# Pre-norm linear attention and mixture-of-experts block on eight cores: key products of the first half in two pairs of tiles, and one transposition of the FFN moved ahead of a half chunk

## The chip, the cores and the metric

The kernel runs on the 8 cores of one Trainium2 chip. Each core takes half of one of four sequences (512 of its 1024 tokens) for its output, and computes the keys of all 1024 tokens. The cores don't exchange anything. The metric is the device time of the slowest core in microseconds (us), median of three runs.

## What is computed

```python
x = L0_attn_x                                  # 4 x 1024 x 256, float32
x = x + attention(layernorm(x), Wq, bq, Wk, bk, Wv, bv, Wo, bo, ln_g, ln_b)
x = x + ffn(layernorm(x), gate_w, bias_e, up_w, down_w, shared_up, shared_down)

# attention, 16 heads of 16:
q = softmax(x @ Wq.T + bq, over the 16 channels of a head)
k = softmax(x @ Wk.T + bk, over the tokens of the sequence)
state = k.T @ v  per head;  out = layernorm(q @ state) * ln_g + ln_b;  out @ Wo.T + bo

# ffn: relu(x @ up.T)**2 @ down.T for 4 shared and 16 routed chunks of 128 hidden
# channels; a router picks 4 of 16 experts for each token, with weights
```

`layernorm(x)` is (x - mean) / sqrt(var + 1e-5) without gain. Everything is float32; the products that need it are made of three passes over operands split into a high and a low part (`w_hi`·`a_hi`, `w_lo`·`a_hi`, `w_hi`·`a_lo`).

## The kernel before, in words

Each engine has its own instruction list, written out by hand, and the lists wait for one another on semaphores. An engine runs its list strictly in order, so an instruction that waits holds up all that stands behind it. The five lists are SyncE (`sync`, DMA issues), TensorE (`tensor`), ScalarE (`scalar`, ACT), VectorE (`vector`, DVE) and GpSimd (`gpsimd`, POOL).

**Input.** SyncE issues, in this order: tiles 0 and 1 of `x_tok`, tiles 2 and 3, the key weights `raw_k`, tiles 4 and 5, tiles 6 and 7, the query weights `raw_q`, and then the rest. A tile is 128 tokens by 256 channels; tiles 0 to 3 are the core's own half ("first half"), 4 to 7 the other.

**Normalising.** For each of the groups x0 (tiles 0, 1), x1 (tiles 2, 3) and x2 (tiles 4 to 7) VectorE takes statistics (`x_stats`, L873, and `ln_var`, L835 and L838), ScalarE a logarithm and an exponential (`ln_root`, L633 and L635), VectorE a correction (`ln_norm`, L855 to L862) and then `(x - mean) * root` into `xn` (`apply`, L866; tiles 1 and 7 are made by ScalarE in `x_apply`, L658). In the list before, VectorE takes the statistics of x0 and of x1, and only then corrects x0.

**First half.** TensorE first runs 16 products of a constant (`warm`, L295), 3 more once x0 has its variance, 5 more once x1 has its own. They have no result that is used. `x_turn(0)` (L302) transposes the four tiles of `xn` into two banks, one for each half of the channels; ScalarE copies each bank to `xT_hi` (`x_high`, L664) and VectorE makes `xT_lo` from the difference (`x_low`, L880). `key(0)` (L312) makes the keys of all 512 tokens in 12 products of 512 columns: four of `w_hi` with `xT_hi`, four of `w_lo` with `xT_hi`, four of `w_hi` with `xT_lo`. `w_hi` of the keys is ScalarE's copy of `raw_k` (L753), `w_lo` is GpSimd's difference (L1153). Then follow `query(0)` (L341), `x_turn(1)`, `query(1)` and `key(1)`.

**FFN, first chunks.** The normalised tokens `fn` of the second layernorm (they lie in `q_tok`) are again made in two pairs of tiles; pair 0 gives the tokens of half 0. `f_turn(j)` (L455) transposes pair j, ScalarE makes `f_hi` (`f_high`, L697), VectorE `f_lo` (`f_low`, L980). The first EARLY = 4 chunks are multiplied half by half: `up_by_half(0, ...)` for the tokens of half 0, then `up_by_half(1, ...)` (L506, six products of 256 columns for one half chunk). `gate(j)` (L468) makes the router's logits of a pair, `x1_turn` (L478) transposes the residual. After this all chunks run over all 512 tokens (L506 up, L541 and L552 down).

Of the kernel before, what the change touches and what calls it, by code (L numbers as in the profile page):

```python
# [14 lines left out]
F32 = mybir.dt.float32  # L15
F32R = mybir.dt.float32r
ALU = mybir.AluOpType
ACT = mybir.ActivationFunctionType
# [3 lines left out]
P = 128  # L22
# [13 lines left out]
EARLY = 4  # L36
# [12 lines left out]
def layer_kernel(nc, x, weights, rows, columns, identity, masks, out):  # L49
# [16 lines left out]
    with ExitStack() as ctx:  # L66
# [224 lines left out]
        def _(pe):  # L291
            def warm(n, at):

                for _ in range(n):
                    pe.matmul(bank[:, at, 0:P], ones_c[:], ones_c[:], start=True, stop=True)  # L295

            def x_turn(h):
# [8 lines left out]
            def key_pass(h, c, w, a):  # L306

                for k in range(KC):
                    pe.wait_ge(xT_lo_done if a is xT_lo else xT_hi_done, h * KC + k + 1)
                    at = K_W + k * C + c * P  # L310
                    first, last = w is w_hi and a is xT_hi and k == 0, a is xT_lo and k == KC - 1
                    mm = pe.matmul(bank[:, K_BANK[h][c], :], w[:, at:at + P], a[:, k, h * TOK:(h + 1) * TOK],  # L312
                                   start=first, stop=last)
                if last:
                    mm.then_inc(k_full, 1)

            def key(h):
                pe.wait_ge(k_w_hi, 1)
                if h == 0:

                    for c in range(KC):
                        key_pass(h, c, w_hi, xT_hi)
                    pe.wait_ge(k_w_lo, 1)
                    for c in range(KC):
                        key_pass(h, c, w_lo, xT_hi)
                    for c in range(KC):
                        key_pass(h, c, w_hi, xT_lo)
                else:
                    for c in range(KC):
                        key_pass(h, c, w_hi, xT_hi)  # L330
                        key_pass(h, c, w_lo, xT_hi)
                        key_pass(h, c, w_hi, xT_lo)

            def tokens_by_weights(dst, a_hi, a_lo, t, w_at, first, lo_ready=None):

# [221 lines left out]
            pe.wait_ge(ones_set, 1)  # L557
            warm(16, 7)
            pe.wait_ge(var_ready, LN_ORDER["x0"] + 1)
            warm(3, 7)  # L560
            pe.wait_ge(var_ready, LN_ORDER["x1"] + 1)
            warm(5, 7)
            pe.wait_ge(ident_in, 16)
            x_turn(0)
            key(0)
            query(0)
            x_turn(1)
            query(1)
            key(1)
            prepare_wo()  # L570
            e_turn(0)
            x_by_e(0, 0)
# [26 lines left out]
            warm(2, WARM_BANK)  # L599
            up_by_half(0, range(1))  # L600
            gate(0)
            up_by_half(0, range(1, EARLY))
            f_turn(1)
            for c in range(KC):
                x1_turn(1, c)
            up_by_half(1, range(1))
# [19 lines left out]
        def _(act):  # L626
# [34 lines left out]
            def x_high(h):  # L661
                for c in range(KC):
                    act.wait_ge(xT_full, h * KC + c + 1)
                    a.activation(xT_hi[:, c, h * TOK:(h + 1) * TOK], bank[:, XT_BANK[h][c], :], ACT.Copy).then_inc(  # L664
                        xT_hi_done, 1)

            def k_exponent(c):
# [90 lines left out]
            act.wait_ge(norm_ready, 3)  # L758
            x_apply(7)
            x_high(1)  # L760
            act.wait_ge(o_in, 16)
            act.wait_ge(columns_in, 16)
            for k in range(KC):
# [54 lines left out]
        def _(dve):  # L818
# [28 lines left out]
            def ln_norm(name):  # L847

                lo, hi = LN_GROUPS[name]
                dve.wait_ge(root_ready, LN_ORDER[name] + 1)  # L850
                dve.wait_ge(dve_step, halved[name])
                r = root[:, :, lo:hi]
                for n in range(hi - lo):
                    one = slice(n, n + 1)
                    last = v.tensor_scalar(r[:, 2, one], r[:, 1, one], r[:, 1, one], r[:, 3, one], ALU.mult, ALU.mult)  # L855
# [12 lines left out]
            def x_stats(name):  # L868
                lo, hi = LN_GROUPS[name]
                for t in range(lo, hi):  # L870
                    if t % 2 == 0:
                        dve.wait_ge(x_in[t // 2], 16)
                    last = v.bn_stats(stats[:, t, :], x_tok[:, t, :])  # L873
                then(last)

            def x_low(h):
                for c in range(KC):
# [270 lines left out]
        def _(pool):  # L1148
# [24 lines left out]
            pool.wait_ge(ones_set, 1)  # L1173
            for k in range(KC):
# [80 lines left out]
```

## Time and profile before

| | us |
|---|---|
| Median of three runs (lowest, highest) | 110.19 (109.64, 110.93) |
| The profiled execution, its own time | 110.27 |
| Its span on the slowest core (core 3) | 108.5 |
| Spans of the eight cores, 0 to 7 | 107.4, 107.2, 107.4, 108.5, 108.3, 107.9, 108.0, 107.8 |
| TensorE busy in that span | 102.9 (95%) |
| VectorE, ScalarE, GpSimd busy | 78.0, 52.7, 36.5 |

The span runs from a core's first instruction to its last; 1.8 us of the execution's time lie outside it. The granted TensorE clock is 0.996 to 1.000 on every core.

### The profile page before, as it was taken

Reading aid. Unit: us, or ns where it says so; the run is one execution under the profiler, and the core shown is the slowest. Engines: PE = TensorE matmul, PEld = TensorE weight load, DVE = VectorE, ACT = ScalarE, POOL = GpSimd, SP = SyncE. Lnnn points to the kernel's source line nnn. Section 1 sums busy time; section 2 is a strip of 40 time slices with the busy share of each in tenths; the row PEclk is TensorE's granted clock in tenths of the full one; section 3 lists DMA queues with packets and bytes.
Section 4 is the critical chain, followed back from the end, with each engine's and each line's share of the span. In section 5 each row is a group of like instructions: output and inputs, shape, how many; then the busy total and the mean of one; then the engine's idle time right before and its main releaser. Section 6 shows DMA issues by size and latency. Waiting matters only on the chain.

```text
span 108.5 us, 1762 instructions; the slowest of 8 cores (107.2 to 108.5 us)
## 1 busy us (share of the span) xinstructions
PE 102.9 (95%) x606; PEld 89.3 (82%) x606; DVE 78.0 (72%) x204; ACT 52.7 (49%) x115; POOL 36.5 (34%) x35
## 2 busy tenths in 40 slices
PE   6988899999999999999999999999999999999990
PEld 6985689879999899797988788888888888888880
DVE  0459998897946788942687259999977777777481
ACT  4124628769654457645882957456444422222200
POOL 0002471459695400039000084775764400000000
PEclk9999999999999999999999999999999999999999
DMA  2899899500600500003720069979456000000005
GB/s 70 184 258 172 155 320 379 224 0 0 193 3 12 187 0 0 0 0 86 211 95 0 12 116 186 329 218 307 207 121 266 0 0 0 0 6 0 0 0 193
DMA packets 4216, 12.24 MB, mean 113 GB/s; under 512 B 608, under 2 KB 1120, under 8 KB 3824
## 3 DMA queue, kind: packets, MB, share of 16 engines
q1 hardware_dynamic: 4064, 12.06, 38.6%
q8 instruction: 5, 0.08, 0.3%
q10 hardware_dynamic: 144, 0.07, 0.2%
q14 instruction: 3, 0.02, 0.1%
HBM read 11.57 MB, written 0.56 MB: 112 GB/s over the span
## 4 chain that ended last, share of the span: by engine, by line
PE 86%; DMA 5%; DVE 3%; ACT 2%; issue 1%; SPq 0%; DVEq 0%
PE bank L506 27%; PE bank L541 23%; PE bank L384 7%; PE bank L312 5%; DMA x_tok<-x 5%; PE bank L443 3%; PE bank L341 3%; PE bank L552 3%; PE bank L295 2%; PE bank L431 2%; PE bank L495 2%; PE bank L468 1%; PE bank L302 1%; PE bank L376 1%; ACT f_hi L697 1%; PE bank L397 1%
## 5 line engine op out<-in xcount | busy, mean ns | idle before, releaser
L1158 POOL TENSOR_TENSOR w_lo<-raw_f,w_hi 128x512 fp32r<-128x512 f32 x20 | 25.7, 1292 | 34.6 <-ACT w_hi L686 21.9
L717 ACT ACTIVATE xT_hi<-bank 128x512 fp32r<-128x512 f32 x20 | 12.0, 599 | 22.4 <-DVE bank L1054 22.2
L1061 DVE TENSOR_TENSOR xT_lo<-bank,xT_hi 128x512 fp32r<-128x512 f32 x20 | 13.5, 681 | 3.9 <-ACT xT_hi L717 3.8
L506 PE MATMUL bank<-f_hi,w_hi 128*128 128x512 f32 (+1 forms) x48 | 13.5, 363 | 0.5 <-ACT f_hi L697 0.5
L506 PE MATMUL bank<-f_lo,w_hi 128*128 128x512 f32 (+1 forms) x48 | 13.3, 358 | 0.0
L506 PE MATMUL bank<-f_hi,w_lo 128*128 128x512 f32 (+1 forms) x48 | 13.1, 353 | 0.0
L686 ACT ACTIVATE w_hi<-raw_f 128x512 fp32r<-128x512 f32 x20 | 12.3, 626 | 0.0
L295 PE MATMUL bank<-ones_c 128*128 128x128 f32 x70 | 10.5, 311 | 1.4 <-DVE eps_c L1065 1.1
L1054 DVE SCALAR_TENSOR_TENSOR bank<-bank,e_chan 128x512 f32<-128x512 f32 x16 | 11.2, 699 | 0.5
L541 PE MATMUL bank<-xT_hi,w_hi 128*128 128x512 f32 x36 | 11.2, 392 | 0.0
L295 PEld LDWEIGHTS bank<-ones_c 128*128 128x128 f32 x70 | 9.9, 224 | 1.6 <-DVE eps_c L1065 1.1
L541 PE MATMUL bank<-xT_hi,w_lo 128*128 128x512 f32 x36 | 11.1, 390 | 0.0
L541 PE MATMUL bank<-xT_lo,w_hi 128*128 128x512 f32 x36 | 11.1, 389 | 0.0
L506 PEld LDWEIGHTS bank<-f_hi,w_hi 128*128 128x128 f32 x48 | 8.3, 189 | 2.0 <-ACT f_hi L697 0.9
L506 PEld LDWEIGHTS bank<-f_lo,w_hi 128*128 128x128 f32 x48 | 8.5, 188 | 1.7 <-DVE f_lo L980 0.4
L506 PEld LDWEIGHTS bank<-f_hi,w_lo 128*128 128x128 f32 x48 | 8.5, 189 | 1.3
L541 PEld LDWEIGHTS bank<-xT_hi,w_hi 128*128 128x128 f32 x36 | 6.7, 188 | 1.7 <-ACT xn L743 0.4
L384 PE MATMUL bank<-e_tok,xn 128*128 128x128 f32 x64 | 7.7, 277 | 0.2 <-ACT e_tok L675 0.2
L541 PEld LDWEIGHTS bank<-xT_lo,w_hi 128*128 128x128 f32 x36 | 6.8, 188 | 1.4
L541 PEld LDWEIGHTS bank<-xT_hi,w_lo 128*128 128x128 f32 x36 | 6.8, 188 | 1.4
L384 PEld LDWEIGHTS bank<-e_tok,xn 128*128 128x128 f32 x64 | 7.4, 192 | 0.5 <-ACT e_tok L675 0.5
L1050 DVE SCALAR_TENSOR_TENSOR e_chan<-bank,e_tok 128x512 f32<-128x512 f32 x8 | 5.5, 688 | 2.9 <-PE bank L506 2.8
(156 smaller groups left out, 176.3 us busy)
## 6 DMA issues: line engine op xcount, KB each, us to landing
raw_f<-weights SPq DMA_DIRECT2D x10, 512.0 KB, 7.0
e_tok<-g_dram SPq DMA_DIRECT2D x2, 1024.0 KB, 7.8
x_tok<-x SPq DMA_DIRECT2D x4, 256.0 KB, 5.9
xn<-g_dram SPq DMA_DIRECT2D x1, 1024.0 KB, 9.0
xn<-g_dram SPq DMA_DIRECT2D x1, 512.0 KB, 6.3
row_c<-rows SPq DMA_DIRECT2D x1, 392.0 KB, 11.0
raw_k<-weights SPq DMA_DIRECT2D x1, 256.0 KB, 6.3
raw_q<-weights SPq DMA_DIRECT2D x1, 256.0 KB, 7.7
```

Source lines behind the costliest of these rows:

```text
L295: pe.matmul(bank[:, at, 0:P], ones_c[:], ones_c[:], start=True, stop=True)
L312: mm = pe.matmul(bank[:, K_BANK[h][c], :], w[:, at:at + P], a[:, k, h * TOK:(h + 1) * TOK], start=first, stop=last)
L341: mm = pe.matmul(dst, a[:, k, t * P:(t + 1) * P], w[:, w_at + k * C:w_at + (k + 1) * C], start=first and n == 0, stop=n == 3 * KC - 1, ski ...
L384: mm = pe.matmul(bank[:, XE_BANK[c][k], c * P:(c + 1) * P], xn[:, t, k * P:(k + 1) * P], e_tok[:, t, c * P:(c + 1) * P], start=t == 0, sto ...
L506: mm = pe.matmul(bank[:, HID_BANKS[j % len(HID_BANKS)], tokens], w[:, at:at + P], a[:, k, tokens], start=n == 0, stop=n == 3 * KC - 1)
L541: mm = pe.matmul(bank[:, DOWN_BANKS[c], :], w[:, col:col + P], part[:, j % HB, :], start=j == 0 and n == 0, stop=j == CH - LATE - 1 and n ...
L686: a.activation(w_hi[:, f_columns(j)], f_raw(j), ACT.Copy).then_inc(f_w_hi, 1)
L717: a.activation(y_hi[:, j % HB, :], y, ACT.Copy).then_inc(y_hi_done, 1)
L1050: v.scalar_tensor_tensor(out=u[:, j % HB, :], in0=hid, scalar=0.0, in1=g_of(e), op0=ALU.max, op1=ALU.mult).then_inc(weighed, 1)
L1054: v.scalar_tensor_tensor(out=bank[:, Y_BANKS[j % YR], :], in0=hid, scalar=0.0, in1=u[:, j % HB, :], op0=ALU.max, op1=ALU.mult).then_inc(ro ...
L1061: v.tensor_tensor(y_lo[:, j % HB, :], bank[:, Y_BANKS[j % YR], :], y_hi[:, j % HB, :].bitcast(F32), ALU.subtract).then_inc(y_lo_done, 1)
L1158: g.tensor_tensor(w_lo[:, f_columns(j)], f_raw(j), w_hi[:, f_columns(j)].bitcast(F32), ALU.subtract).then_inc(f_w_lo, 1)
```

## The change

TensorE's list: `x_turn(0)` and `key(0)` become `x_turn_pair(j)` and `key_pair(j, w, a)` for two pairs of tiles, with products of 256 columns. The warm products are 16 and 6 ahead of pair 0's transposes (all before x1's variance), and 4 behind them. ScalarE makes `xT_hi` of a pair in one instruction, and `ln_root("x1")` moves behind that of pair 0. VectorE corrects and applies x0 ahead of the statistics of x1, takes tile 4's statistics ahead of x1's correction, and makes `xT_lo` in two pairs around the rest of x2's statistics. The correction of the four tiles of x2 takes two instructions for the four of before. GpSimd's first wait is for one tile of `xn`, and `o_bias` waits for all six. In the FFN `f_turn(1)` comes one half chunk sooner.

```diff
             warm(16, 7)
             pe.wait_ge(var_ready, LN_ORDER["x0"] + 1)
-            warm(3, 7)
-            pe.wait_ge(var_ready, LN_ORDER["x1"] + 1)
-            warm(5, 7)
+            warm(6, 7)
             pe.wait_ge(ident_in, 16)
-            x_turn(0)
-            key(0)
+            x_turn_pair(0)
+            warm(4, 7)
+            pe.wait_ge(k_w_hi, 1)
+            key_pair(0, w_hi, xT_hi)
+            x_turn_pair(1)
+            pe.wait_ge(k_w_lo, 1)
+            key_pair(0, w_lo, xT_hi)
+            key_pair(1, w_hi, xT_hi)
+            key_pair(1, w_lo, xT_hi)
+            for j in range(2):
+                key_pair(j, w_hi, xT_lo)
             query(0)
...
             gate(0)
-            up_by_half(0, range(1, EARLY))
+            up_by_half(0, range(1, EARLY - 1))
             f_turn(1)
+            up_by_half(0, range(EARLY - 1, EARLY))
...
+            def x_high_pair(j):
+                act.wait_ge(xT_full, j + 1)
+                a.activation(xT_hi[:, :, j * 2 * P:(j + 1) * 2 * P],
+                             bank[:, XT_BANK[0][j], :].rearrange("p (k n) -> p k n", k=KC), ACT.Copy).then_inc(
+                                 xT_hi_done, 1)
...
             ln_root("x0")
-            ln_root("x1")
             act.wait_ge(norm_ready, 1)
             x_apply(1)
             act.wait_ge(k_in, 16)
             a.activation(w_hi[:, K_W:K_W + PIECE], raw_k[:], ACT.Copy).then_inc(k_w_hi, 1)
-            x_high(0)
-            ln_root("x2")
+            x_high_pair(0)
+            ln_root("x1")
+            x_high_pair(1)
             act.wait_ge(q_in, 16)
             a.activation(w_hi[:, Q_W:Q_W + PIECE], raw_q[:], ACT.Copy).then_inc(q_w_hi, 1)
+            ln_root("x2")
...
             x_stats("x0")
             ln_var("x0")
+            ln_norm("x0")
+            apply(xn[:, 0, :], x_tok[:, 0, :], 0, xn_dve)
             x_stats("x1")
             ln_var("x1")
-            ln_norm("x0")
-            apply(xn[:, 0, :], x_tok[:, 0, :], 0, xn_dve)
+            x_stats("x2", (4,))
             ln_norm("x1")
             for t in (2, 3):
                 apply(xn[:, t, :], x_tok[:, t, :], t, xn_dve)
-            x_stats("x2")
+            x_low_pair(0)
+            x_stats("x2", (5, 6, 7))
             ln_var("x2")
-            x_low(0)
+            x_low_pair(1)
             ln_norm("x2")
...
-            pool.wait_ge(xn_dve, 3)
+            pool.wait_ge(xn_dve, 1)
             split_lo(k_w_hi, K_W, raw_k[:], k_w_lo)
```

ScalarE at the start, from the first `ln_root` to the copy of the query weights (`root<-mv,eps_c` and `root<-root` are one `ln_root`, `xT_hi<-bank` is `x_high`). Before:

```order
L633 ACTIVATE root<-mv,eps_c 128x2 [waits var_ready,ones_set]
L635 ACTIVATE root<-root 128x2 [waits log_ready]
L633 ACTIVATE root<-mv,eps_c 128x2 [waits var_ready]
L635 ACTIVATE root<-root 128x2 [waits log_ready]
L658 ACTIVATE xn<-x_tok,root 128x256 [waits norm_ready]
L753 ACTIVATE w_hi<-raw_k 128x512 [waits k_in]
L664 ACTIVATE xT_hi<-bank 128x512 [waits xT_full] x2
```

And now:

```order
L653 ACTIVATE root<-mv,eps_c 128x2 [waits var_ready,ones_set]
L655 ACTIVATE root<-root 128x2 [waits log_ready]
L678 ACTIVATE xn<-x_tok,root 128x256 [waits norm_ready]
L778 ACTIVATE w_hi<-raw_k 128x512 [waits k_in]
L683 ACTIVATE xT_hi<-bank 128x2x256 [waits xT_full]
L653 ACTIVATE root<-mv,eps_c 128x2 [waits var_ready]
L655 ACTIVATE root<-root 128x2 [waits log_ready]
L683 ACTIVATE xT_hi<-bank 128x2x256 [waits xT_full]
```

The `ln_root` of x1 has moved from ahead of the wait for TensorE's first transposes (`xT_full`) to behind it.

TensorE at the start, from the warm products to the first query product. Before:

```order
L295 MATMUL bank<-ones_c 128x128 x24
L302 MATMUL bank<-ident_c,xn 128x128 x8
L312 MATMUL bank<-xT_hi,w_hi 128x512 x4
L312 MATMUL bank<-xT_hi,w_lo 128x512 x4
L312 MATMUL bank<-xT_lo,w_hi 128x512 x4
```

And now:

```order
L295 MATMUL bank<-ones_c 128x128 x22
L303 MATMUL bank<-ident_c,xn 128x128 x4
L295 MATMUL bank<-ones_c 128x128 x4
L323 MATMUL bank<-xT_hi,w_hi 128x256 x4
L303 MATMUL bank<-ident_c,xn 128x128 x4
L323 MATMUL bank<-xT_hi,w_lo 128x256 x4
L323 MATMUL bank<-xT_hi,w_hi 128x256 x4
L323 MATMUL bank<-xT_hi,w_lo 128x256 x4
L323 MATMUL bank<-xT_lo,w_hi 128x256 x8
```

The eight transposes stand in two groups of four, with 4 warm products and the first key products between them; the key products have half the columns and are twice as many.

TensorE around the second transposition of the FFN (`ident_c,q_tok` is `f_turn(1)`, `ident_c,x_tok` is `x1_turn`, the rest is `up_by_half`; the first three rows are the last half chunk of half 0). Before:

```order
L506 MATMUL bank<-f_hi,w_hi 128x256 [waits f_w_lo,f_w_hi]
L506 MATMUL bank<-f_hi,w_hi 128x256
L506 MATMUL bank<-f_hi,w_lo 128x256 x2
L506 MATMUL bank<-f_lo,w_hi 128x256 [waits fT_lo]
L506 MATMUL bank<-f_lo,w_hi 128x256
L455 MATMUL bank<-ident_c,q_tok 128x128 [waits fn_dve]
L455 MATMUL bank<-ident_c,q_tok 128x128 [waits fn_act]
L455 MATMUL bank<-ident_c,q_tok 128x128 x2
L478 MATMUL bank<-ident_c,x_tok 128x128 [waits x1_done]
```

And now:

```order
L467 MATMUL bank<-ident_c,q_tok 128x128 [waits fn_dve]
L467 MATMUL bank<-ident_c,q_tok 128x128 [waits fn_act]
L467 MATMUL bank<-ident_c,q_tok 128x128 x2
L518 MATMUL bank<-f_hi,w_hi 128x256 [waits f_w_lo,f_w_hi,fT_hi]
L518 MATMUL bank<-f_hi,w_hi 128x256
L518 MATMUL bank<-f_hi,w_lo 128x256 x2
L518 MATMUL bank<-f_lo,w_hi 128x256 [waits fT_lo]
L518 MATMUL bank<-f_lo,w_hi 128x256
L490 MATMUL bank<-ident_c,x_tok 128x128 [waits x1_done]
```

The six products of the last half chunk of half 0 now stand between the four transposes of pair 1 and those of the residual.

## Rows read from the trace of the kernel before

**Rows 1.** Spans and granted clock of two cores.
```profile
core 3: 108.5 us, clock 1.000
core 5: 107.9 us, clock 1.000
```

**Rows 2.** Chain of waits, core 3: start us, us, what.
```profile
1.17 5.26 DMA x_tok<-x
```

**Rows 3.** Timeline of TensorE, core 3: start us, us, instruction, count, idle before.
```profile
9.93 1.09 PE L302 MATMUL bank<-ident_c,xn 128*128 128x128 f32 x6 [0.45 <-DVE xn L866]
14.52 0.47 PE L341 MATMUL bank<-w_hi,xT_hi 128*128 128x256 f32 x2
```

**Rows 4.** Timeline of core 5, TensorE, ScalarE and GpSimd.
```profile
1.05 8.52 PE L295 MATMUL bank<-ones_c 128*128 128x128 f32 x48 [1.05 <-DVE eps_c L1065]
9.41 1.04 PE L302 MATMUL bank<-ident_c,xn 128*128 128x128 f32 x8
10.05 1.09 ACT L664 ACTIVATE xT_hi<-bank 128x512 fp32r<-128x512 f32 x2 [1.33 <-PE bank L302]
10.79 1.36 PE L312 MATMUL bank<-xT_hi,w_hi 128*128 128x512 f32 x4 [0.34 <-ACT xT_hi L664]
12.19 1.29 POOL L1153 TENSOR_TENSOR w_lo<-raw_q,w_hi 128x512 fp32r<-128x512 f32 x1 [1.54 <-ACT w_hi L757]
13.81 0.40 PE L341 MATMUL bank<-w_hi,xT_hi 128*128 128x256 f32 x2
```

**Rows 5.** Busy time by stretch, core 5: us, TensorE (instructions), loads, DVE, ACT, POOL, clock, DMA, GB/s.
```profile
6.00:7.00 1.00, 1.00 (x7) 1.00 (x7) 0.93 (x6) 0.42 (x3) 0.00 (x0) 1.00 0.81 197
8.00:9.00 1.00, 1.00 (x12) 1.00 (x11) 0.93 (x6) 0.72 (x2) 0.00 (x0) 1.00 1.09 367
```

**Rows 6.** The same view of core 3.
```profile
5.00:6.00 1.00, 1.00 (x11) 1.00 (x11) 0.17 (x1) 0.50 (x2) 0.00 (x0) 1.00 0.83 180
```

**Rows 7.** Timeline of VectorE, core 3, tiles 2 and 3 and what follows them.
```profile
8.71 0.45 DVE L855 TENSOR_SCALAR root<-root 128x1 f32<-128x1 f32 x2
9.46 0.73 DVE L866 TENSOR_SCALAR xn<-x_tok,mv,root 128x256 f32<-128x256 f32 x2
10.11 1.40 DVE L873 BATCH_NORM_STATS2 stats<-x_tok 128x6 f32<-128x256 f32 x4
12.03 1.28 DVE L880 TENSOR_TENSOR xT_lo<-bank,xT_hi 128x512 fp32r<-128x512 f32 x2
```

**Rows 8.** Timeline of core 3, ScalarE's root and VectorE's next instruction, undelayed.
```profile
46.13 0.30 ACT L633 ACTIVATE root<-mv,eps_c 128x2 f32<-128x2 f32 x1 [0.66 <-DVE mv L835]
46.70 0.46 DVE L855 TENSOR_SCALAR root<-root 128x1 f32<-128x1 f32 x2 [0.40 <-ACT root L635]
```

**Rows 9.** Key weights: issue in the timeline of SyncE, and us to landing.
```profile
1.64 0.42 SPq L245 DMA_DIRECT2D raw_k<-weights  x1
...
raw_k<-weights SPq DMA_DIRECT2D x1, 256.0 KB, 6.3
```

**Rows 10.** Timeline of core 3 around the second transposition of the FFN.
```profile
47.87 0.40 PE L506 MATMUL bank<-f_hi,w_hi 128*128 128x256 f32 x2
48.59 0.60 PE L455 MATMUL bank<-ident_c,q_tok 128*128 128x128 f32 x4
49.03 0.60 PE L478 MATMUL bank<-ident_c,x_tok 128*128 128x128 f32 x4
49.88 0.50 PE L506 MATMUL bank<-f_hi,w_hi 128*128 128x256 f32 x2 [0.25 <-ACT f_hi L697]
50.60 0.50 PE L506 MATMUL bank<-f_lo,w_hi 128*128 128x256 f32 x2
50.94 0.29 PE L468 MATMUL bank<-gate_parts,f_hi 128*128 128x32 f32 x2
...
47.58 0.60 ACT L692 ACTIVATE q_tok<-x_tok,root 128x256 f32<-128x256 f32 x1 [0.92 <-DVE root L862]
49.23 0.60 ACT L697 ACTIVATE f_hi<-bank 128x512 fp32r<-128x512 f32 x1 [1.04 <-PE bank L455]
```

More of the change, by code:

```diff
@@ L295, in warm, with x_turn_pair @@
                     pe.matmul(bank[:, at, 0:P], ones_c[:], ones_c[:], start=True, stop=True)
+            def x_turn_pair(j):
+                for c in range(KC):
+                    for t in (2 * j, 2 * j + 1):
+                        if c == 0:
+                            pe.wait_ge(*xn_ready(t))
+                        mm = pe.transpose(bank[:, XT_BANK[0][j], c * 2 * P + (t % 2) * P:c * 2 * P + (t % 2 + 1) * P],
+                                          xn[:, t, c * P:(c + 1) * P], ident)
+                mm.then_inc(xT_full, 1)
             def x_turn(h):
@@ L304, in x_turn, with key_pair, key_pass @@
                     mm.then_inc(xT_full, 1)
-            def key_pass(h, c, w, a):
+            def key_pair(j, w, a):
+                pe.wait_ge(xT_lo_done if a is xT_lo else xT_hi_done, j + 1)
+                tokens = slice(j * 2 * P, (j + 1) * 2 * P)
+                for c in range(KC):
+                    for k in range(KC):
+                        at = K_W + k * C + c * P
+                        mm = pe.matmul(bank[:, K_BANK[0][c], tokens], w[:, at:at + P], a[:, k, tokens],
+                                       start=j == 0 and w is w_hi and a is xT_hi and k == 0,
+                                       stop=j == 1 and a is xT_lo and k == KC - 1, skip_group_check=True)
+                    if j == 1 and a is xT_lo:
+                        mm.then_inc(k_full, 1)
+            def key_pass(c, w, a):
                 for k in range(KC):
-                    pe.wait_ge(xT_lo_done if a is xT_lo else xT_hi_done, h * KC + k + 1)
+                    pe.wait_ge(xT_lo_done if a is xT_lo else xT_hi_done, KC + k + 1)
                     at = K_W + k * C + c * P
                     first, last = w is w_hi and a is xT_hi and k == 0, a is xT_lo and k == KC - 1
-                    mm = pe.matmul(bank[:, K_BANK[h][c], :], w[:, at:at + P], a[:, k, h * TOK:(h + 1) * TOK],
+                    mm = pe.matmul(bank[:, K_BANK[1][c], :], w[:, at:at + P], a[:, k, TOK:2 * TOK],
                                    start=first, stop=last)
@@ L315, in key_pass, with key @@
                     mm.then_inc(k_full, 1)
[L317 to L332, printed above, removed]
+            def key():
+                for c in range(KC):
+                    key_pass(c, w_hi, xT_hi)
+                    key_pass(c, w_lo, xT_hi)
+                    key_pass(c, w_hi, xT_lo)
             def tokens_by_weights(dst, a_hi, a_lo, t, w_at, first, lo_ready=None):
@@ L568, in _ @@
             query(1)
-            key(1)
+            key()
             prepare_wo()
@@ L659, in x_apply, with x_high @@
                              bias=root[:, 4, t:t + 1]).then_inc(xn_act, 1)
-            def x_high(h):
+            def x_high_pair(j):
[3 more added lines that the diff above has]
+                                 xT_hi_done, 1)
+            def x_high():
                 for c in range(KC):
-                    act.wait_ge(xT_full, h * KC + c + 1)
-                    a.activation(xT_hi[:, c, h * TOK:(h + 1) * TOK], bank[:, XT_BANK[h][c], :], ACT.Copy).then_inc(
+                    act.wait_ge(xT_full, KC + c + 1)
+                    a.activation(xT_hi[:, c, TOK:2 * TOK], bank[:, XT_BANK[1][c], :], ACT.Copy).then_inc(
                         xT_hi_done, 1)
@@ L753, in _ @@
             a.activation(w_hi[:, K_W:K_W + PIECE], raw_k[:], ACT.Copy).then_inc(k_w_hi, 1)
-            x_high(0)
-            ln_root("x2")
+            x_high_pair(0)
+            ln_root("x1")
+            x_high_pair(1)
             act.wait_ge(q_in, 16)
             a.activation(w_hi[:, Q_W:Q_W + PIECE], raw_q[:], ACT.Copy).then_inc(q_w_hi, 1)
+            ln_root("x2")
             act.wait_ge(norm_ready, 3)
             x_apply(7)
-            x_high(1)
+            x_high()
             act.wait_ge(o_in, 16)
@@ L852, in ln_norm @@
                 r = root[:, :, lo:hi]
-                for n in range(hi - lo):
-                    one = slice(n, n + 1)
-                    last = v.tensor_scalar(r[:, 2, one], r[:, 1, one], r[:, 1, one], r[:, 3, one], ALU.mult, ALU.mult)
+                if hi - lo > 2:
+                    then(v.tensor_tensor(r[:, 2], r[:, 1], r[:, 1], ALU.mult))
+                    last = v.tensor_tensor(r[:, 2], r[:, 2], r[:, 3], ALU.mult)
+                else:
+                    for n in range(hi - lo):
+                        one = slice(n, n + 1)
+                        last = v.tensor_scalar(r[:, 2, one], r[:, 1, one], r[:, 1, one], r[:, 3, one], ALU.mult,
+                                               ALU.mult)
                 then(last)
@@ L866, in apply, with x_stats, x_low_pair @@
                 v.tensor_scalar(dst, src, mv[:, n, 0:1], root[:, 2, n:n + 1], ALU.subtract, ALU.mult).then_inc(done, 1)
[L868 to L872, printed above, removed]
+            def x_stats(name, tiles=None):
+                for t in tiles or range(*LN_GROUPS[name]):
+                    dve.wait_ge(x_in[t // 2], 16)
                     last = v.bn_stats(stats[:, t, :], x_tok[:, t, :])
                 then(last)
+            def x_low_pair(j):
+                dve.wait_ge(xT_hi_done, j + 1)
+                tokens = slice(j * 2 * P, (j + 1) * 2 * P)
+                v.tensor_tensor(xT_lo[:, :, tokens], bank[:, XT_BANK[0][j], :].rearrange("p (k n) -> p k n", k=KC),
+                                xT_hi[:, :, tokens].bitcast(F32), ALU.subtract).then_inc(xT_lo_done, 1)
             def x_low(h):
@@ L1173, in _ @@
             pool.wait_ge(ones_set, 1)
+            pool.wait_ge(xn_dve, 6)
             for k in range(KC):
```

## The prediction

> **What bounds the kernel now.** I read the spans of the cores first: core 3 is the slowest with 108.5 us, core 5 has 107.9, all at a granted clock near 1 [rows 1]. Then the chain of waits: from 11 us on it is TensorE almost to the end, so what the first half of the change is worth is the shift of TensorE's first query product, called Q here. The cores bear this out: core 3 has Q at 14.52 [rows 3] and ends 93.98 us later; core 5 has it at 13.81 [rows 4] and ends 94.09 later. The tail behind Q is one length; a core's span is its Q plus 94.
>
> What sets Q differs by core. On core 3 the second load of `x_tok` takes 5.26 us and lands at 6.43 [rows 2]; the statistics of tiles 2 and 3 start then, and TensorE stands idle between transposes [rows 3]. On core 5 that load was no wait. There the 48 records of the 24 warm products run without a gap until TensorE's transposes begin at 9.41 [rows 4]: the warm products themselves are the bound. The reader sees why in the busy time by stretch: between 6 and 7 us core 5 has 7 of them in a us, between 8 and 9 it has 12 [rows 5], and core 3 has 11 already between 5 and 6 [rows 6]. The granted clock reads 1.00 in all three stretches, so the step from 1.2 to 2.4 GHz shows only in the rate; it comes after matmuls without a pause on both cores, and some 2.5 us later on core 5. The Trainium skill, "TensorE: Matmul & The Clock Gate", Part 1, says that the point of the step shifts from run to run with the same kernel; these two cores agree.
>
> **The first half, step by step.** I follow core 5, the core with the latest start of the transposes, and call T the start of the first transposes, E the time at which tile 3 of `xn` is done.
>
> T. Warm products ahead of it: 24 before, 22 now, 48 and 44 records. At the fast rate one record starts 0.11 us behind the other, as the four transposes from 48.59 to 49.03 do [rows 10]. T = 9.41 - 0.44 = 8.97. Correcting x0 sooner buys nothing there, since the warm products hide it.
>
> T to E, now one serial chain. Transposes of a pair to ScalarE's copy: 4 transposes, as for a bank before, 9.41 to 10.05 = 0.64. Copy to the next ScalarE instruction: two copies take 1.09 and one 0.60, so 0.49. This next instruction is now `ln_root("x1")`, which stood ahead of this wait before. Its start to VectorE's correction is 0.57, 46.13 to 46.70 [rows 8]. Correction to the end of tile 3: 8.71 to 9.46 + 0.73 = 1.48 [rows 7]. Sum 3.18: E = 12.15. Had the key weights been later than the transposes they would hold this chain: on core 3 they land at 1.64 + 6.3 = 7.94 [rows 9] and their copy frees ScalarE at about 8.5, against a copy of pair 0 that would start at about 8.4; on core 5 they don't bind.
>
> E to Q. VectorE's list: `xT_lo` of pair 0 starts 0.08 ahead of E (10.11 against 10.19 in [rows 7]) and passes the engine on after 0.59 (two take 1.28, one 0.69). From the statistics of four tiles to the start of `xT_lo` it was 10.11 to 12.03 = 1.92; one tile fewer (its statistics went to tile 4's place, where VectorE has nothing to do) is 0.33 less, 1.59. `xT_lo` of pair 1 takes 0.69. It ends at E + 2.79. TensorE then has one group of four products of 256 columns, 0.12 each (six in 47.87 to 48.59 [rows 10]), with 0.04 to start and 0.08 for the restart: Q = E + 3.4. Two other chains end just ahead. TensorE's: E + 0.6 to the second copy, 0.74 to the product behind it (10.05 to 10.79 [rows 4]), 12 products, 1.44: E + 2.8. GpSimd's low part of the query weights: ScalarE's copy ends at E + 1.7, 0.08, and 1.29 [rows 4]: E + 3.1. So freeing one doesn't help.
>
> Q = 8.97 + 3.18 + 3.4 = 15.55, where core 5 had 13.81 and the slowest core 14.52. The same chain gives core 3, with T at about 7.7 and held by the key weights to an effective 7.85, Q = 14.4: nothing lost there. The halved products cost nothing by themselves: 24 at 0.12 are as long as 12 at 0.23. The new form of x2's correction saves some 0.3 us on VectorE, and it is needed: tile 6 is done at about E + 4.9, and its transpose is due at Q + 1.5 + 0.2 = E + 5.1. Were that cover gone, up to 0.3 us would be added. `o_bias` on GpSimd waits for six tiles now instead of three, until E + 4.9, with its use by TensorE some 3 us later. Price of the first half: 15.55 - 14.52 = +1.03 us, from -0.1 (core 3 alone counts) to +1.5 (a clock step 1 us later than core 5's, at half its price in T, and `x2` late).
>
> **The FFN.** Now [rows 10]: the last half chunk of half 0 starts at 47.87, the transposes at 48.59, the residual's at 49.03 and end at 49.47. TensorE stands until 49.88 for `f_hi` and again before 50.60 for `f_lo`, and the logits start at 50.94. Without stalls they would start at 49.47 + 0.72 = 50.19. In the changed order the first transpose can go at 47.92, the second waits for ScalarE's tile, which ends at 47.58 + 0.60 = 48.18, so at 48.22; the fourth starts at 48.44; ScalarE copies from 48.8 to 49.4, VectorE is done at 50.1. TensorE meanwhile: half chunk from 48.55 to 49.27 or 49.37, residual to 49.71 or 49.81, then six products, whose last two need `f_lo` at about 50.2 and find it. The logits start at 50.43 to 50.53: 0.41 to 0.51 gained, I take 0.45. From there the chain is TensorE again, and nothing of it is pinned to a time, since router and loads are shifted with the logits. Bounds: 0 (the wait for ScalarE's tile eats it) and 0.75 (both stalls vanish, no new one).
>
> **Sum.** Span 15.55 + 94.09 - 0.45 = 109.19 us on core 5. The profiled execution took 110.27 for a span of 108.5, so 1.77 lie around it: 110.96. That execution is 0.08 above the median of its runs, so I forecast 110.9 against 110.19, 0.6% slower. A measurement of this kernel tells about 1% from no change, so this counts as no change.
>
> **Rivals.**
> 1. *The late load still decides.* The clock step falls early on all cores, and only a load as late as core 3's counts. For it speaks that core 3 was the slowest; against it, that one core of eight with a late step is enough, and the two cores shown differ by 2 us or more in it. Q = 14.4, less 0.45: span 107.9 to 108.1, 109.8 us, 0.4% faster.
> 2. *Half way.* The latest step comes at about 6 us: T some 0.5 sooner, Q 15.0, span 108.6, 110.4 us. For it: four of the eight spans are below core 5's. No change.
> 3. *The pairs overlap as meant.* Slower needs that `ln_root("x1")` really waits behind TensorE. If the warm products ended before pair 0 was applied on all cores, the early correction of x0 would show and Q fall to 13.8 or below: 109.2 us or less, faster by 0.9% or more. Against it: the 48 gapless records.
> 4. *The clock falls back.* Slower by more: between T + 1.9 and E + 1.3, some 2.6 us, TensorE has only four transposes and four key products. If the clock steps back to 1.2 GHz there, products go from 12 to 7 in a us [rows 5]; work of 1.5 to 3 us would take as much again. It decides from the point at which the key products of pair 1 start. Against it: core 3 paused for 0.45 us in the same place [rows 3] and its products behind are at full rate. 112.4 to 113.9, I take 112.7 us. The Trainium skill, "TensorE: Matmul & The Clock Gate", Part 4, says that transposes do not count as activity for the clock; by that rule this pause would be barer still. No row of this trace separates the two, since its transposes never stand alone for long.
>
> **How the numbers follow.** Forecast 0.55, rival 1 0.13, rival 2 0.17, rival 3 0.05, rival 4 0.10. The forecast's own range is 110.4 to 111.5. The range: 109.7 takes in rival 1, 112.0 the upper bound of the first half (+0.5) and of the FFN at nothing (+0.45); outside are rival 4 and most of rival 3. Faster by over 1% (below 109.1): part of rival 3 and a share of 1, 0.06. Slower by over 1% (above 111.3): rival 4 and about a quarter of the forecast, 0.26. Within 1%: 0.68.
>
> **What would show it.** Right: the slowest core is one whose warm products end late; on it `ln_root` of x1 follows the first `xT_hi` copy at once, and Q lies 6.6 us behind the first transpose, where it was 4.4; TensorE idles for about a us before the second transposes; the logits of pair 1 come 0.4 to 0.5 us sooner counted from Q, with a small wait for ScalarE's tile in their place. Wrong: Q of the slowest core at or below 14.5; the `ln_root` of x1 ahead of the copy or free of TensorE; matmuls of 128 columns at 7 in a us after 9 us; a tail behind Q that is not 93.6 us.

## The result and the profile after

The changed kernel takes 111.77 us (four runs, 111.65 to 111.93). The ratio to the kernel before is 1.013, with a 95% interval of 1.009 to 1.017. So it is slower by 1.3% (the two medians, 111.77 and 110.19, give 1.4%), where 0.6% was forecast. The time lies in the stated range (109.7 to 112.0), but outside the forecast's own range (110.4 to 111.5), and beyond the 1% that had been called "no change" with a chance of 0.68. All ratios here leave out the executions that fell in a slower state, such as one of e8's four (122.69 us, granted clock 0.84 on two cores of one die); the medians take in every run.

The spans first, against [rows 1]. Core 1 is now the slowest:

```profile
core 1: 110.1 us, clock 0.997
core 3: 109.3 us, clock 1.000
core 5: 109.8 us, clock 0.997
```

TensorE's list on core 1 up to the first query product answers to [rows 3, 4] (start us, us, instruction, idle before):

```profile
8.97 0.60 PE L303 MATMUL bank<-ident_c,xn 128*128 128x128 f32 x4
9.41 1.06 PE L295 MATMUL bank<-ones_c 128*128 128x128 f32 x8
10.35 0.71 PE L323 MATMUL bank<-xT_hi,w_hi 128*128 128x256 f32 x4
11.95 0.87 PE L303 MATMUL bank<-ident_c,xn 128*128 128x128 f32 x4 [0.88 <-DVE xn L898]
12.57 0.71 PE L323 MATMUL bank<-xT_hi,w_lo 128*128 128x256 f32 x4
13.50 0.74 PE L323 MATMUL bank<-xT_hi,w_hi 128*128 128x256 f32 x4 [0.22 <-ACT xT_hi L683]
14.08 0.64 PE L323 MATMUL bank<-xT_hi,w_lo 128*128 128x256 f32 x4
14.56 0.64 PE L323 MATMUL bank<-xT_lo,w_hi 128*128 128x256 f32 x4
16.00 0.74 PE L323 MATMUL bank<-xT_lo,w_hi 128*128 128x256 f32 x4 [0.81 <-DVE xT_lo L909]
16.58 0.40 PE L353 MATMUL bank<-w_hi,xT_hi 128*128 128x256 f32 x2
```

T, the first transposes, is 8.97 and Q, the first query product, 16.58, 7.61 us behind. The reader should see two pauses: 0.88 us ahead of pair 1's transposes, which had been worked out, and 0.81 us ahead of the last key products, which had not. The second one leads to VectorE's list on the same core (against [rows 7]) and to GpSimd's:

```profile
10.72 0.46 DVE L886 TENSOR_SCALAR root<-root 128x1 f32<-128x1 f32 x2 [1.69 <-ACT root L655]
11.48 0.73 DVE L898 TENSOR_SCALAR xn<-x_tok,mv,root 128x256 f32<-128x256 f32 x2
12.13 0.69 DVE L909 TENSOR_TENSOR xT_lo<-bank,xT_hi 128x512 fp32r<-128x512 f32 x1
12.73 1.07 DVE L903 BATCH_NORM_STATS2 stats<-x_tok 128x6 f32<-128x256 f32 x3
13.83 0.38 DVE L862 BATCH_NORM_AGGREGATE mv<-stats 128x2 f32<-128x6 f32 x4
14.25 1.11 DVE L865 TENSOR_SCALAR root<-mv 128x4 f32<-128x4 f32 x1
15.27 0.68 DVE L909 TENSOR_TENSOR xT_lo<-bank,xT_hi 128x512 fp32r<-128x512 f32 x1
```

```profile
14.05 1.29 POOL L1191 TENSOR_TENSOR w_lo<-raw_q,w_hi 128x512 fp32r<-128x512 f32 x1 [5.26 <-ACT w_hi L783]
```

E, the end of tile 3, is 11.48 + 0.73 = 12.21. L865 is the halving of x2's variance, four numbers a partition. Its row before, on core 3:

```profile
11.96 0.17 DVE L838 TENSOR_SCALAR root<-mv 128x4 f32<-128x4 f32 x1
```

It took 0.17 us before and takes 1.11 us now, on all eight cores. It starts 0.20 us behind GpSimd's split of the query weights and ends with it (14.25 + 1.11 = 15.36, against 14.05 + 1.29 = 15.34). `xT_lo` of pair 1 stands behind it, and TensorE behind that.

The FFN, TensorE on core 1, answers to [rows 10]:

```profile
50.02 0.86 PE L467 MATMUL bank<-ident_c,q_tok 128*128 128x128 f32 x4
50.63 0.49 PE L518 MATMUL bank<-f_hi,w_hi 128*128 128x256 f32 x2
51.43 0.60 PE L490 MATMUL bank<-ident_c,x_tok 128*128 128x128 f32 x4
51.79 0.48 PE L518 MATMUL bank<-f_hi,w_hi 128*128 128x256 f32 x2
52.63 0.29 PE L480 MATMUL bank<-gate_parts,f_hi 128*128 128x32 f32 x2
```

Both waits for `f_hi` and `f_lo` are gone; four transposes take 0.86 with the wait for ScalarE's tile in them, where they took 0.60. The tail from Q to the span's end is 93.45 to 93.69 us on the eight cores, mean 93.57, against 93.98 to 94.19, mean 94.06, before: 0.49 us shorter.

### The profile page after: what moved, and what is told of

Read it like the earlier page. It is cut to its first block, busy times and chain, and to the rows that moved or that the text cites. A ratio compares the mean times of both kernels' runs of the same rounds, so it can differ in the third digit from the quotient of the medians.

```text
span 110.1 us, 1792 instructions; the slowest of 8 cores (108.9 to 110.1 us)
## 1 busy us (share of the span) xinstructions
PE 103.9 (94%) x622; PEld 91.7 (83%) x622; DVE 78.3 (71%) x202; ACT 52.8 (48%) x115; POOL 36.4 (33%) x35
## 4 chain that ended last, share of the span: by engine, by line
PE 88%; DVE 7%; ACT 2%; issue 1%; DVEq 0%
PE bank L518 26%; PE bank L553 22%; PE bank L295 9%; PE bank L396 7%; PE bank L353 3%; PE bank L564 3%; PE bank L335 3%; PE bank L455 2%; PE bank L443 2%; PE bank L507 2%; PE bank L480 1%; PE bank L388 1%; DVE root L865 1%; PE bank L467 1%; DVE xT_lo L909 1%; PE bank L409 1%
## 5 line engine op out<-in xcount | busy, mean ns | idle before, releaser
L295 PE MATMUL bank<-ones_c 128*128 128x128 f32 x74 | 12.1, 332 | 1.1 <-DVE eps_c L1101 1.1
L295 PEld LDWEIGHTS bank<-ones_c 128*128 128x128 f32 x74 | 11.6, 246 | 1.1 <-DVE eps_c L1101 1.1
L1086 DVE SCALAR_TENSOR_TENSOR e_chan<-bank,xn 128x512 f32<-128x512 f32 x8 | 5.5, 688 | 3.0 <-PE bank L518 2.5
```

The lines of the kernel that those rows point to most:

```text
L1086: v.scalar_tensor_tensor(out=u[:, j % HB, :], in0=hid, scalar=0.0, in1=g_of(e), op0=ALU.max, op1=ALU.mult).then_inc(weighed, 1)
```

## The experiments

**The FFN part alone (e1)**

```diff
--- before
-            up_by_half(0, range(1, EARLY))
+            up_by_half(0, range(1, EARLY - 1))
             f_turn(1)
+            up_by_half(0, range(EARLY - 1, EARLY))
```

> The kernel before with the FFN part of the change alone. If the FFN part is worth what the tail behind the first query product shows (about 0.5 us shorter in the changed kernel), the ratio to before is about 0.995 and the distance from the first query product to the span's end is 93.5 to 93.7 us on every core, where it was 94.0 to 94.1. If that shortening came from the first half's new order instead (warmer clock, shifted loads), it stays at 94.0 and the ratio at 1.000.

110.06 us (12 runs), ratio 0.999 (0.996 to 1.003): 0.4 us can't be told from nothing in the whole time, which also moves with Q: in each execution the clock's step and the loads come at other moments. The tail can tell: 93.56 to 93.80, mean 93.66, so 0.41 us shorter than before.

**The first half alone (e9)**

```diff
--- changed
-            up_by_half(0, range(1, EARLY - 1))
+            up_by_half(0, range(1, EARLY))
             f_turn(1)
-            up_by_half(0, range(EARLY - 1, EARLY))
```

> The changed kernel without the FFN part. If the FFN part is worth 0.4 to 0.5 us and nothing in it depends on the first half, the tail behind the first query product is 94.0 to 94.1 us again, the time is 112.1 to 112.3 and the ratio to before 1.016 to 1.019. If the FFN part brings nothing beside the new first half, ratio 1.013.

112.26 us, ratio 1.018 (1.016 to 1.021); the tail is back at 93.90 to 94.12. With e1: the FFN part is worth 0.4 to 0.5 us with either first half, and the first half alone costs 1.8%.

**Query weights copied sooner (e2).** The split that collides is moved away.

```diff
--- changed
             ln_root("x1")
-            x_high_pair(1)
             act.wait_ge(q_in, 16)
             a.activation(w_hi[:, Q_W:Q_W + PIECE], raw_q[:], ACT.Copy).then_inc(q_w_hi, 1)
+            x_high_pair(1)
             ln_root("x2")
```

> The changed kernel with ScalarE's copy of the query weights ahead of the second xT_hi copy, so GpSimd's split of them runs some 1.5 us sooner. Theory A, VectorE's halving of x2's variance (0.17 us before, 1.11 now) waits for GpSimd's split that runs beside it: the halving falls back to about 0.2 us, xT_lo of pair 1 comes 0.9 us sooner, first transpose to first query product goes from 7.6 to about 6.7 us, and the kernel is 0.8 to 0.9 us faster than the changed one (about 110.9 against 111.8). Theory B, the halving is slow by its place behind the four aggregations or by the busy DMAs: it still takes 1.1 us and the time stays at 111.8.

112.94 us, ratio 1.023 (1.020 to 1.026): the halving is back at 0.17 us on every core, as theory A said, and yet the kernel is 1% slower still than the changed one. Two things had not been expected. First, the split meets something else. VectorE on core 1, and GpSimd beside it:

```profile
10.40 1.79 DVE L898 TENSOR_SCALAR xn<-x_tok,mv,root 128x256 f32<-128x256 f32 x2
```

```profile
10.46 1.26 POOL L1191 TENSOR_TENSOR w_lo<-raw_q,w_hi 128x512 fp32r<-128x512 f32 x1 [0.72 <-ACT w_hi L782]
```

On cores 0 and 1 the split now meets the two instructions that apply tiles 2 and 3: 1.79 us instead of 0.73 on core 1, where the second is done at 12.19, 0.47 behind the split's end. On cores 3 to 7 it meets the last correction of x1, just ahead of the applies, which takes 1.11 us or more instead of 0.16. Core 3, where the split runs from 10.78 to 12.05:

```profile
10.96 1.11 DVE L894 SCALAR_TENSOR_TENSOR root<-mv,root 128x2 f32<-128x2 f32 x1
```

On core 2, where the load of the query weights came late, the split starts after the apply; there E to Q is 14.95 - 11.53 = 3.42 us, the 3.4 of the prediction. Second, on six cores the clock fell. Core 4, busy time by stretch (us; TensorE, loads, DVE, ACT, POOL; granted clock; DMA; GB/s):

```profile
8.00:10.00 2.00, 2.00 (x18) 1.89 (x17) 0.63 (x3) 1.27 (x4) 1.09 (x1) 1.00 1.03 252
10.00:12.00 2.00, 0.16 (x3) 0.02 (x1) 1.93 (x6) 0.24 (x1) 1.26 (x1) 1.00 0.98 200
12.00:14.00 2.00, 2.00 (x9) 1.69 (x9) 1.97 (x7) 0.60 (x1) 0.00 (x0) 0.52 1.00 357
14.00:16.00 2.00, 2.00 (x12) 2.00 (x12) 1.86 (x12) 0.77 (x3) 0.00 (x0) 0.63 1.04 383
16.00:18.00 2.00, 2.00 (x19) 2.00 (x18) 1.87 (x5) 0.34 (x1) 1.13 (x4) 1.00 0.97 338
```

TensorE is busy 0.16 of 2 us between 10 and 12, and from 12 on the granted clock is about 0.5, that is 1.2 GHz, until some 15 us. In that state T to Q is 8.55 to 8.85 us on the six cores, against 7.52 and 7.74 on the two that kept 2.4 GHz. This is rival 4 of the prediction, in a kernel that was made for another purpose. The length of the pause alone does not tell which core falls: core 1 stands still for 1.95 us ahead of pair 1's transposes and keeps 2.4 GHz, cores 3 and 4 stand for 1.83 and 1.84 and lose it.

**The same with the pause filled (e7)**

```diff
--- e2
             key_pair(0, w_hi, xT_hi)
+            warm(8, 7)
             x_turn_pair(1)
```

> e2 (query weights copied early) with 8 warm products more in the pause ahead of pair 1's transposes. In e2 six cores showed a granted clock of 0.5 from about 12.7 us for some 3 us, the two cores with the least delay none. If the pause of TensorE is the cause: no core falls (clock 0.995 or more on all), first transpose to first query product is 7.5 to 7.8 us where VectorE's apply meets the split and 6.7 to 7.5 where not, and the time is 111.0 to 111.8 against 112.9. If it was the draw of those runs or another load, cores still fall and the time stays near 112.9.

111.83 us, ratio 1.015 (1.012 to 1.018). In all four runs no core is below a granted clock of 0.996, where each of the six runs of e2 has four to six cores at 0.985. So it takes the pause of TensorE for the clock to fall here, and not the draw of the runs alone. T to Q is 7.62 to 7.63 on the three cores where the last correction of x1 still meets the split (1.12 us), against 8.55 to 8.73 on the five such cores of e2: the fall cost 0.9 to 1.1 us.

**Fewer warm products (e8)**

```diff
--- changed
-            warm(6, 7)
+            warm(2, 7)
```

> The changed kernel with 2 warm products in place of 6 ahead of pair 0's transposes. If the warm products set the start T of the transposes and with it the whole chain, T is 0.88 us sooner (four products, eight records of 0.11) and the first query product 0.4 to 0.9 sooner, less where the key weights land late: 111.0 to 111.4 us. If the pause behind them then lets the clock fall, or the load of the key weights holds the chain on all cores, 111.8 or more, with a granted clock below 0.99 in the first case.

111.65 us (four runs; without the one at 122.69 the median is 111.56), ratio 1.012 (1.008 to 1.016): no gain to be told. T does come sooner, 6.73 to 7.87 instead of 7.65 to 8.97, but T to Q grows from 7.6 to as much as 9.03, for the load and, on three cores, for the clock. Core 2, TensorE:

```profile
9.67 0.71 PE L323 MATMUL bank<-xT_hi,w_hi 128*128 128x256 f32 x4 [1.28 <-ACT xT_hi L683]
11.27 1.23 PE L303 MATMUL bank<-ident_c,xn 128*128 128x128 f32 x4 [0.88 <-DVE xn L898]
12.14 1.20 PE L323 MATMUL bank<-xT_hi,w_lo 128*128 128x256 f32 x4
```

It waits 1.28 us for the first copy, which stands behind the key weights, 0.88 for pair 1, and then four products take 1.20 where they took 0.71; its mean clock is 0.984, as on cores 0 and 4. Core 5 has nearly the same two waits as core 0 (0.84 and 0.88 against 0.73 and 0.89), and its clock did not fall. In two of the three other executions one core fell. The expectation's first half held (T is sooner), its price did not.

**The root of x1 ahead (e3)**

```diff
--- changed
+            ln_root("x1")
             x_high_pair(0)
-            ln_root("x1")
             x_high_pair(1)
```

> The changed kernel with ln_root of x1 ahead of the first xT_hi copy, so that it no longer waits for TensorE's first transposes. If the chain warm products, transposes, copy, root, correction is what made the first half later, pair 1 is applied 0.8 to 1.3 us sooner and the first query product comes about as much sooner: 110.6 to 111.0 us. The halving may still meet GpSimd's split, which moves with the second copy: then 1.1 us for it as in the changed kernel. If instead the place of the root doesn't matter (pair 1 waits for its load or for VectorE), the time stays at 111.8.

110.89 us, ratio 1.005 (1.003 to 1.007), 0.9 us faster than the changed kernel. E is 9.92 to 11.13 instead of 10.89 to 12.21. The collision stays on six cores with 1.11 us for the halving; cores 1 and 2, where the split starts later, show 0.17.

**Both edits (e4)**

```diff
--- changed
+            ln_root("x1")
             x_high_pair(0)
-            ln_root("x1")
-            x_high_pair(1)
             act.wait_ge(q_in, 16)
             a.activation(w_hi[:, Q_W:Q_W + PIECE], raw_q[:], ACT.Copy).then_inc(q_w_hi, 1)
+            x_high_pair(1)
             ln_root("x2")
```

> Both edits. If they are two separate costs, the gains add up: the first query product 6.0 us or less behind the first transpose less the 1.2 us of the root chain, so 5.3 to 5.6, span 108.0 to 108.5, time 109.7 to 110.2, level with the kernel before or up to 0.7% faster. If they are one cost seen twice (whichever chain is freed, the other ends at the same time), it is no better than the better of the two single edits.

110.16 us, ratio 1.000 (0.997 to 1.003). The halving takes 0.17 on all cores, the granted clock stays at 0.996 or above in all twelve runs, and Q is 13.66 to 14.60. With the root ahead the pause that had let the clock fall in e2 is short: 0.25 us ahead of pair 1's transposes on core 2.

**The halving by columns (e5)**

```diff
--- changed
-                done(v.tensor_scalar(root[:, 3, lo:hi], mv[:, lo:hi, 1], EPS, -0.5, ALU.add, ALU.mult))
+                if name == "x2":
+                    for t in range(lo, hi):
+                        one = v.tensor_scalar(root[:, 3, t:t + 1], mv[:, t:t + 1, 1], EPS, -0.5, ALU.add, ALU.mult)
+                    done(one)
+                else:
+                    done(v.tensor_scalar(root[:, 3, lo:hi], mv[:, lo:hi, 1], EPS, -0.5, ALU.add, ALU.mult))
```

> The changed kernel with the halving of x2's variance as four instructions of one column each instead of one of four columns; GpSimd's split of the query weights still starts 0.2 us ahead of it. Theory A1, what waits for GpSimd is a VectorE instruction that moves an even number of elements from SBUF to SBUF (the 128x1 corrections went by the same split undisturbed in the kernel before): the four take about 0.2 us each, 0.8 together, none waits, and E to the first query product is 3.9 to 4.1 us instead of 4.37. Theory A2, any VectorE instruction out of SBUF waits for GpSimd: the first of the four takes 1.1 us and E to Q is 4.8 or more. Theory B, it is the place in the list: also 1.1 for the first.

111.05 us (one run, so no ratio). VectorE on core 2, and GpSimd's split there:

```profile
14.19 0.34 DVE L867 TENSOR_SCALAR root<-mv 128x1 f32<-128x1 f32 x4
14.44 0.68 DVE L914 TENSOR_TENSOR xT_lo<-bank,xT_hi 128x512 fp32r<-128x512 f32 x1
15.04 0.26 DVE L886 TENSOR_TENSOR root<-root 128x4 f32<-128x4 f32 x1
```

```profile
13.98 1.29 POOL L1196 TENSOR_TENSOR w_lo<-raw_q,w_hi 128x512 fp32r<-128x512 f32 x1 [3.65 <-ACT w_hi L783]
```

Four instructions of one number a partition take 0.34 us together in the middle of the split; one of four numbers took 1.11. E to Q is 3.60 us on that core and 3.60 or 3.61 on the others, better than the 3.9 to 4.1 expected, since such an instruction is shorter than its 0.2. So it is the form of the instruction that waits, not its place. `xT_lo`, out of PSUM and SBUF, is not held up. The next one, a product of two SBUF operands, is: 0.26 us instead of the 0.14 that the same line takes in the changed kernel once the split is over.

**xT_lo ahead of the halving (e6)**

```diff
--- changed
-            def ln_var(name):
+            def ln_var(name, between=None):
...
                 last.then_inc(var_ready, 1)
+                if between:
+                    between()
...
-            ln_var("x2")
-            x_low_pair(1)
+            ln_var("x2", lambda: x_low_pair(1))
```

> The changed kernel with xT_lo of pair 1 ahead of the halving, so that nothing TensorE waits for stands behind the halving; GpSimd's split is where it was. Theory A (the halving waits for GpSimd, and costs only because xT_lo stands behind it): the first query product is 0.85 to 0.95 us sooner (E + 3.4 to 3.5), the halving shows the rest of GpSimd's split as its length, 0.3 to 0.6 us, and the time is about 110.9. Rival: xT_lo itself, which reads SBUF and PSUM, waits for GpSimd in its turn: no gain, 111.8.

110.94 us, ratio 1.007 (1.004 to 1.009). Nothing is removed, and the halving waits as before. Core 2:

```profile
13.76 0.66 DVE L911 TENSOR_TENSOR xT_lo<-bank,xT_hi 128x512 fp32r<-128x512 f32 x1
14.34 0.66 DVE L867 TENSOR_SCALAR root<-mv 128x4 f32<-128x4 f32 x1
```

It ends at 15.00, the split (13.68 + 1.29) at 14.97. E to Q is 3.29 to 3.31 us on the eight cores. That the halving meets the split costs about 0.9 us (E to Q is 4.37 with the meeting and 3.43 without it, in e4), and only because `xT_lo` stood behind it.

**Root ahead and xT_lo ahead (e10): e3 and e6 together**

```diff
--- changed
+            ln_root("x1")
             x_high_pair(0)
-            ln_root("x1")
             x_high_pair(1)
...
-            ln_var("x2")
-            x_low_pair(1)
+            ln_var("x2", lambda: x_low_pair(1))
```

> The changed kernel with ln_root of x1 ahead of the first xT_hi copy (e3) and xT_lo of pair 1 ahead of the halving (e6), GpSimd's splits where the change put them. If the two losses are independent, E comes as in e3 (10.0 to 11.1) and the first query product at E + 3.3 as in e6: 13.4 to 14.4 on the cores, 109.9 to 110.2 us. If with the earlier E another wait takes over (the split of the query weights at E + 3.1, the key weights' load), E to Q is 3.6 or more and the time 110.4 or more.

110.06 us, ratio 1.000 (0.998 to 1.002). Q is 13.42 to 14.32, E to Q 3.30 to 3.31 on seven cores (3.53 on core 7, where T is late and TensorE itself is the bound). The two losses add up, 0.8 to 0.9 us each, and without them the kernel is level with e1: together they are the whole price of the first half.

**Pairs on the old order of statistics (e11)**

```diff
--- e6
             ln_root("x0")
+            ln_root("x1")
...
             x_high_pair(0)
-            ln_root("x1")
             x_high_pair(1)
...
             ln_var("x0")
-            ln_norm("x0")
-            apply(xn[:, 0, :], x_tok[:, 0, :], 0, xn_dve)
             x_stats("x1")
             ln_var("x1")
-            x_stats("x2", (4,))
+            ln_norm("x0")
+            apply(xn[:, 0, :], x_tok[:, 0, :], 0, xn_dve)
             ln_norm("x1")
             for t in (2, 3):
                 apply(xn[:, t, :], x_tok[:, t, :], t, xn_dve)
+            x_stats("x2", (4, 5))
             x_low_pair(0)
-            x_stats("x2", (5, 6, 7))
+            x_stats("x2", (6, 7))
...
             x_turn_pair(0)
-            warm(4, 7)
+            warm(2, 7)
+            x_turn_pair(1)
             pe.wait_ge(k_w_hi, 1)
             key_pair(0, w_hi, xT_hi)
-            x_turn_pair(1)
+            key_pair(1, w_hi, xT_hi)
             pe.wait_ge(k_w_lo, 1)
             key_pair(0, w_lo, xT_hi)
-            key_pair(1, w_hi, xT_hi)
             key_pair(1, w_lo, xT_hi)
...
-            pool.wait_ge(xn_dve, 1)
+            pool.wait_ge(xn_dve, 3)
```

> Pairs and the FFN part, but the statistics, roots and corrections of x0 and x1 in the order of the kernel before, GpSimd's splits behind the three tiles as before, xT_lo of pair 1 ahead of the halving, and both pairs' transposes ahead of the key products. E comes as early as before (8.6 to 10.2) and E to the first query product is 3.8 us by the rows (copy of pair 1, 24 short products, xT_lo of pair 1), against 4.33 before: with the FFN's 0.4 some 0.9 us faster than before, 109.2 to 109.5. If the order of statistics was not the loss and the pairs themselves are, E to Q stays at 4.3 and it is level with e1, 110.0.

109.45 us (11 runs), ratio 0.994 (0.991 to 0.996): faster than both kernels. E to Q is 3.8 us on every core, as worked out, against 4.32 to 4.52 before. Core 5 is its slowest core, because there the second load of `x_tok` landed at 7.04 us; TensorE:

```profile
9.54 0.76 PE L303 MATMUL bank<-ident_c,xn 128*128 128x128 f32 x4 [1.09 <-DVE xn L900]
10.59 0.82 PE L303 MATMUL bank<-ident_c,xn 128*128 128x128 f32 x4
11.16 0.71 PE L323 MATMUL bank<-xT_hi,w_hi 128*128 128x256 f32 x4
12.09 0.74 PE L323 MATMUL bank<-xT_hi,w_hi 128*128 128x256 f32 x4 [0.22 <-ACT xT_hi L683]
12.67 1.12 PE L323 MATMUL bank<-xT_hi,w_lo 128*128 128x256 f32 x8
13.63 1.12 PE L323 MATMUL bank<-xT_lo,w_hi 128*128 128x256 f32 x8
14.59 0.40 PE L353 MATMUL bank<-w_hi,xT_hi 128*128 128x256 f32 x2
```

From 12.67 on there is no pause left. So pairs as such need not cost anything; what cost in the changed kernel was the order of the roots and the meeting with the split. How the gain over e1 divides among the shorter products, the order of TensorE's list and the earlier `xT_lo` was not separated.

## Why the prediction was right or wrong

- **The tail as one length.** Held: the eight cores' spans less their Q lie within 0.24 us of each other in the changed kernel.
- **T, set by the warm products.** Held: 44 records run without a gap to 8.97 on the slowest core, the 8.97 that had been worked out for core 5. That the two agree to the hundredth is luck: it was core 1 this time, and core 5 had 8.75, since the point of the clock's step is another in each execution. e8 shows that T moves with the number of warm products, but also that the key weights' load and the clock stand right behind them.
- **T to E, 3.18.** Measured 3.23 or 3.24 on seven cores, 3.99 on core 7, where the copy of pair 0 came late and TensorE waited 0.63 us for it. That the root of x1 waits behind TensorE's transposes was the right cause: e3 took it away and gained 0.9 us.
- **E to Q, 3.4.** This is the step that failed: 4.37. VectorE's list was right in its order and its lengths but for the halving, which had been carried inside the 1.92 us from the statistics to `xT_lo`. In the trace of before, GpSimd's split of the key weights ran beside the statistics there (10.27 to 11.54 on core 3) and had ended when the halving started at 11.96, and its next split began at 13.09: the halving had been read where GpSimd was idle. The text placed GpSimd's split at E + 1.8 to E + 3.1 and the halving at about E + 2.0, and asked only which chain ends last, not whether the two can run side by side. About 0.94 us was missing, the halving's 1.11 less its 0.17; e6 and e2's core 2 show 3.3 to 3.4 where the two don't meet or where nothing stands behind the meeting. Adding 0.94 to the forecast gives 111.8, the measured median; that it fits so closely rests also on the luck with T.
- **The FFN, 0.45.** Measured 0.49 in the tail, 0.41 in e1.
- **The rivals.** 1 to 3 did not occur. The fall of the clock (4) did not either, all cores keep 0.995 or more, but e2 and e8 show that the changed order is close to it: with one more us of pause it falls on six cores of the traced execution, with four warm products less on three.
- **The range and the chances.** The time lies in the range only because that took in the upper bound of the first half, which had been priced for other causes (a late step of the clock, a late `x2`): that it was hit is luck. "Within 1%" with 0.68 was wrong, and "slower by over 1%" with 0.26 came true by a cause that had no share in it.

The trace of before had the warning. VectorE on core 3 near 28 us, and GpSimd (two instructions of 1.04 us):

```profile
28.09 0.10 DVE L921 TENSOR_TENSOR k_sum<-k_sum 128x1 f32<-128x1 f32 x1
28.43 0.90 DVE L921 TENSOR_TENSOR k_sum<-k_sum 128x1 f32<-128x1 f32 x1
```

```profile
28.25 2.08 POOL L1190 TENSOR_TENSOR q_tok<-q_tok,q_sum 128x512 f32<-128x512 f32 x2 [0.84 <-DVE q_sum L909]
```

The same line and shape takes 0.10 with GpSimd idle and 0.90 beside it, ending when GpSimd's first instruction does. Nearer still, beside the same split of the query weights (13.09 to 14.37 on core 3), a correction of x2 took 0.32 us, up to 14.39:

```profile
14.07 0.32 DVE L857 SCALAR_TENSOR_TENSOR root<-root 128x4 f32<-128x4 f32 x1
```

The Trainium skill, "SBUF — State Buffer", section "SBUF: two separate sides", says that VectorE and GpSimd have one pair of SBUF ports in common, held by one of them for a whole instruction while the other waits; on VectorE's side this concerns instructions in a two-port mode or with two SBUF inputs. The traces agree on VectorE's side: 1.11 us for the halving, 1.79 for the two applies, 0.90 for L921, and nothing for `xT_lo`, which reads one of its two inputs from PSUM. That ports are the cause is the page's account; the runs show the waiting.

## What to carry to other kernels

When an edit moves work on GpSimd or VectorE, lay both lists side by side in time, and look for pairs that did not run together before; an instruction of 0.17 us can take 1.1. If a meeting can't be avoided, put what others wait for ahead of it (e6), or give the instruction a form that doesn't wait (e5). Moving the split alone (e2) only made it meet other instructions. An instruction of an in-order engine that is placed behind a wait for TensorE makes a serial chain out of two that ran side by side: one `ln_root` cost 0.9 us. And products that only keep the clock up are part of the schedule, since they can be the bound of the start (T) and the only thing that holds 2.4 GHz through a pause.

## What the runs showed of the hardware

- Whether a VectorE instruction waits for GpSimd hangs on its form: the halving of four numbers a partition waits (1.11 us), the same with one number does not (0.34 us for four of them, in the middle of the same split). An apply of 256 numbers waits too (1.79 us for two, e2), and so do instructions with two operands in SBUF (L894 with two numbers, 1.11 us, e2; L921 with one number, 0.90 us, before). Statistics do not: on core 3 before, four of them take 1.40 us beside a split, 0.33 from one to the next, and three take 1.07 in the changed kernel with GpSimd idle.
- GpSimd loses less. Its split is 1.26 to 1.29 us long where VectorE's instruction starts behind it, as in [rows 4]. Where it starts while the second apply of VectorE runs, it takes 1.44 and 1.41 us (e4, cores 2 and 4) and 1.38 (e7, core 3).
- The clock fell from 2.4 to 1.2 GHz behind a stretch of 2 us in which TensorE was busy 0.16 us (e2, core 4) with 2.00 and 2.00 busy us around it, and rose again some 3 us later. In the changed kernel, with a pause of 0.88 us in the same place, it did not fall on any core. In e8, with waits of 1.28 and 0.88 us on core 2, it did; so it did with 0.58 and 0.89 (core 4), and did not with 0.84 and 0.88 (core 5), nor in e2 with a pause of 1.95 us (core 1). So pauses of one length end both ways, and what decides between them was not found; products in the pause prevented the fall (e7).
- At the start the granted clock reads 1.00 while the matmuls come at 7 in a us; the later fall reads 0.5. So the first rise has to be read from the rate.
